# Three edits between a projection and the layer after it: the output bias added on GpSimd, the result added in memory by a DMA, VectorE's layer written out without a loop

## The chip, the cores and the metric

One Trainium2 chip, of which the kernel uses one core. The metric is device time in microseconds (us) for the whole program. Engines are named as in the profile: PE is TensorE (PEld its weight loads), DVE is VectorE, ACT is ScalarE, POOL is GpSimd, SP is SyncE, which here only issues DMAs.

## The reference, cut to what matters

Two graph networks run one after the other over 50000 nodes with 256 features. The first has three attention layers; the second, which this change is about, is one dot-product attention layer. In this cut `x` is already the output of the first.

```python
h = maximum(_layernorm(x), 0.0)
q = (h @ Wq.T + bq).reshape(N, HEAD_DIM, HEADS) * scaling
k = (h @ Wk.T + bk).reshape(N, HEAD_DIM, HEADS)
v = (h @ Wv.T + bv).reshape(N, HEAD_DIM, HEADS)
s = einsum('edh,edh->eh', q[row], k[col])
attn = softmax of s over the edges of each row
out = segment_sum(attn[:, None, :] * v[col], row)
x = x + (out.reshape(N, -1) @ Wo.T + bo)
```

## The kernel before, in words

Nodes stand in 392 blocks of 128 (one per partition), seven blocks to a batch, 56 batches. The program has six stages, each a function with its own instruction stream for each engine: sorting the edges beside a first projection (`sort_and_project`), three attention layers (`gat_layer` twice, `last_gat_layer`), the projection to q, k and v (`project`, tag qkv), and the dot-product layer (`dot_layer`). The change touches the last two; between two stages all engines meet.

**project** (lines 1663 to 1902). For each block, DVE takes the layer norm's statistics (`bn_stats`, L1751; once a batch `bn_aggr`, L1758, and the variance, L1760), ACT takes the root of a batch's variances (L1824), DVE inverts it (`scale`, L1763), ACT writes the normalised and rectified rows (L1832), PE turns them (L1877), ACT copies them back to SBUF (L1742), PE multiplies by the weights of q (256 columns) and of k and v (512 columns) in four matmuls (L1887), and DVE adds the bias while it takes the products out of PSUM (`take`, two instructions, L1778). DVE also multiplies each node's own q and k (L1784) and sums them by head (L1789). SP loads the batch of rows four ahead (L839, L840) and stores q and kv (L1718). The order on each engine is written out by hand: DVE takes the statistics of a batch two batches (14 blocks) ahead, so the variance of batch a+2 comes at the end of DVE's batch a; ACT asks for it in `root(a.plus(2))` after its own batch a. Products have two PSUM buffers, so the products of block n need block n-2 taken.

**dot_layer** (lines 1911 to 2280). POOL gathers the k and v rows of each block's edges from memory (seven indirect DMAs a batch, L1956). Per block, PE spreads q over the edges (L2158), adds up the weighted messages (L2166), turns the mean (L2174), multiplies it by the output weights (L2183, four matmuls) and adds the bias of the output in one more matmul in bf16 over three rows (L2184). DVE multiplies q by the gathered k (L2037), sums by head (L2042), weighs v (L2049), weighs the own row (L2057), makes the mean (L2065), and takes the output product out of PSUM while it adds x (`finish`, L2074); that is six instructions of 256 elements a block, besides 14 a batch for the softmax, the one-hot matrices (L1024) and the places (L2028). The first of a batch is L972. ACT copies small things out of PSUM (L2238, L2245, L1040) and takes the exponential (L966). SP loads q, the own v, the walls and x (`load_x`), and stores the finished rows (`store`). The output product has one PSUM buffer: L2183 of block n waits until `finish` of block n-1 is done (`row_done`).

Every engine runs `over_batches` (L880): a part written out before the loop, a loop whose body holds four batches, and the last four batches written out. In `dot_layer` the loop makes 13 turns. In `sort_and_project` DVE has no loop; its whole program is written out.

Of the kernel before, what the change touches and what calls it, by code (L numbers as in the profile page):

```python
# [102 lines left out]

class Constants:
    def __init__(self, s):

        self.pool_dma = [s.sem(f"pool_dma{i}") for i in range(4)]
        self.pool_count = [0] * 4
        self.crowded = s.sb("crowded", [P, 1], I32)
# [65 lines left out]
def sort_and_project(nc, k, src, dst, graphs, x, table):  # L175
# [10 lines left out]
    with ExitStack() as ctx:  # L186
# [58 lines left out]
        compared, rows_found, listed, asked, passed = (s.sem(n) for n in (  # L245
            "compared", "rows_found", "listed", "asked", "passed"))
        sorted_, dealt, dealt_turned, dealt_taken, flagged, flags_summed, walled, stored = (s.sem(n) for n in (
            "sorted", "dealt", "dealt_turned", "dealt_taken", "flagged", "flags_summed", "walled", "stored"))
        fetched, fetched_before = k.pool_dma[0], k.pool_count[0]
# [47 lines left out]
        def _(pool):  # L297
# [18 lines left out]
            pool.wait_ge(listed, 64)  # L316
# [10 lines left out]
            k.pool_count[0] += 16 * NG * BC * 2  # L327
# [5 lines left out]
            pool.wait_ge(stored, 64)  # L333
# [486 lines left out]
def load_qkv(nc, k, w_qkv, b_qkv):  # L820

    with ExitStack() as ctx:
# [5 lines left out]
        def _(sp):  # L828
            sp.dma_start(k.w_qkv[:], w_qkv.rearrange("(c p) n -> p c n", p=P)).then_inc(loaded, 16)
            sp.dma_start(k.b_qkv_row[:], b_qkv.rearrange("(o n) -> o n", o=1).to_broadcast([P, 3 * F])).then_inc(loaded, 16)  # L830
            sp.wait_ge(loaded, 32)
# [48 lines left out]
def over_batches(eng, first, batch, batches=NBATCH, ring=RG, size=BATCH):  # L880
# [3 lines left out]
    looped = batches // ring - 1  # L884
    with eng.Fori(0, looped) as turn, eng.register() as number:
        for h in range(ring):

            eng.reg_mov(number, turn * ring + h)
            i = eng.snap(number, min_val=0, max_val=looped * ring - 1)
            batch(Batch(turn, h, i, ring, size), ring)  # L890
# [772 lines left out]
def project(nc, k, tag, x, parts, er=None):  # L1663
# [8 lines left out]
    with ExitStack() as ctx:  # L1672
# [11 lines left out]
        own = s.sb("own", [P, F])  # L1684
        (own_product, own_summed, passed, chain, chain_scale, variances, roots, scaled, hid, hid_turned, copied, multiplied, taken) = (
# [21 lines left out]
        def _(sp):  # L1707
            def load(a, last=False):

                sp.wait_ge(hid, a.i * BATCH)  # L1710
                load_nodes(sp, x, xin[:, a.s], a.i, loaded[a.s], last and not padded)
# [8 lines left out]

            for h in range(RP):
                load(batch_of(0, h))
            with sp.Fori(0, turns - 2) as turn:
                for h in range(RP):
                    load(batch_of(turn, h + RP))
                    store(batch_of(turn, h))
            for h in range(2 * RP):
                a = batch_of(turns - 2, h)
                if h < RP:
                    load(a.plus(RP), h == RP - 1)  # L1730
                store(a)
            for q in range(2):
                sp.wait_ge(stored[q], 16 * (NBATCH // 2) * len(parts))

# [12 lines left out]
        def _(dve):  # L1747
# [56 lines left out]
            def batch(a, after):  # L1804
                for b in range(BATCH):
# [7 lines left out]
                    if after >= 2:  # L1813
                        statistics(a.plus(2), b)
# [96 lines left out]
def dot_layer(nc, k, graph, q_table, kv_table, x_in, x_out):  # L1911
# [4 lines left out]
    with ExitStack() as ctx:  # L1916
# [3 lines left out]
        q_rows = s.sb("q_rows", [P, 2, BATCH, QROW])  # L1920
        x_rows = s.sb("x_rows", [P, 2, BATCH, F])
# [17 lines left out]
        x_loaded = [s.sem(f"x_loaded{i}") for i in range(2)]  # L1939
        stored = [s.sem(f"stored{i}") for i in range(2)]  # L1940
# [7 lines left out]
        def _(pool):  # L1948
# [11 lines left out]
            with pool.Fori(0, turns) as turn:  # L1960
                for h in range(RG):
                    gather(Batch(turn, h))
            for h in range(RG):
                k.pool_count[h] += turns * 16 * BATCH

        @block.sync
        def _(sp):
# [9 lines left out]
            def load_x(a):  # L1977

                sp.wait_ge(stored[a.q], a.pairs * 32)
                sp.dma_start(x_rows[:, a.q], x_in[bass.ds(a.i * (BATCH * P), BATCH * P), :].rearrange(  # L1980
                    "(b p) f -> p b f", p=P)).then_inc(x_loaded[a.q], 16)

            def store(a, last=False):
                sp.wait_ge(row_done, (a.i + 1) * BATCH)
                m = TAIL_FULL
                if last:
                    n0 = (NBATCH - 1) * BATCH * P
                    sp.dma_start(x_out[n0:n0 + m * P, :].rearrange("(b p) f -> p b f", p=P),
                                 x_rows[:, a.q, 0:m, :]).then_inc(stored[a.q], 16)
                    sp.dma_start(x_out[n0 + m * P:N, :], x_rows[0:TAIL_REST, a.q, m, :]).then_inc(stored[a.q], 16)  # L1990
                else:
                    v = x_out[bass.ds(a.i * (BATCH * P), BATCH * P), :].rearrange("(b p) f -> p b f", p=P)
                    sp.dma_start(v[:, 0:m, :], x_rows[:, a.q, 0:m, :]).then_inc(stored[a.q], 16)
                    sp.dma_start(v[:, m:BATCH, :], x_rows[:, a.q, m:BATCH, :]).then_inc(stored[a.q], 16)

            def first():
# [6 lines left out]
                load_x(Batch(0, 0))  # L2003
# [4 lines left out]
            def batch(a, after):  # L2008
                if after >= 1:
                    load_x(a.plus(1))  # L2010
# [6 lines left out]
                store(a, after == 0)  # L2017
# [660 lines left out]
```

## Time and profile before

| | us |
|---|---|
| median of 3 runs | 5462.13 (5455.76 to 5465.46) |
| the profiled execution | 5459.3 |
| its span, first to last instruction | 5457.6 |
| PE busy | 5041.5 (92%) |
| DVE busy | 4698.7 (86%) |
| ACT busy | 1975.4 (36%) |
| POOL busy | 1695.5 (31%) |

A line of the profile names the line of the kernel, the engine, the operation, and the tiles out<-in. In a timeline each line has its start and its duration in us; x is the number of instructions merged into it, and a bracket behind it tells how long the engine was idle before it and what ended the wait. "issue" there means that the engine waited for nothing that the profile shows. A DVE instruction's duration runs past the start of the next one, so the rate of a busy DVE is read from start to start. A line of windows gives start:end, the length, then the busy time and the count of instructions of PE, PEld, DVE, ACT and POOL, TensorE's granted clock as a share of its full speed, the mean busy share of the 16 DMA engines and what they moved.

### The profile page before, as it was taken

What the parts mean: (1) busy time and instruction counts of PE and PEld (TensorE: products, weight loads), DVE (VectorE), ACT (ScalarE), POOL (GpSimd) and SP (SyncE); (2) the same over time, 40 slices, a digit from 0 to 9 for tenths busy, and PEclk for the clock granted to TensorE, in tenths of its full rate; (3) what the DMA queues carried; (4) which work ended last, traced back from release to release, by engine and by line L of the source; (5) the groups of instructions that cost most, each with busy time, mean ns of one, the idle gap of its engine ahead of it and who ended that gap; (6) DMA issues with size and microseconds to landing.
All of it is one profiled execution on the core that took longest, in us unless ns stands there. A gap on an engine that the chain in (4) does not pass through costs nothing. (4 is left out here: it accounts for less than half of the span.)

```text
span 5457.6 us, 108793 instructions
## 1 busy us (share of the span) xinstructions
PE 5041.5 (92%) x24194; PEld 3588.1 (66%) x24194; DVE 4698.7 (86%) x14482; ACT 1975.4 (36%) x6836; POOL 1695.5 (31%) x1610
## 2 busy tenths in 40 slices
PE   4999799999899999989999979999999889999999
PEld 3777577777677777756666645555555557666666
DVE  7998699999899999968888867777777679999998
ACT  2565355555455555521111122222222222222222
POOL 0001444444254444445555400000000044344432
PEclk9999799999999999989999989999999989999999
DMA  4666455555445555457777745555555477777775
GB/s 133 208 220 202 128 158 157 158 157 158 134 145 158 157 157 158 154 166 241 241 241 241 226 152 182 172 181 174 178 177 176 157 245 250 247 247 251 251 249 181
DMA packets 927321, 1032.64 MB, mean 189 GB/s; under 512 B 77432, under 2 KB 844320, under 8 KB 927144
## 3 DMA queue, kind: packets, MB, share of 16 engines
q1 hardware_dynamic: 838376, 897.74, 50.7%
q0 software_dynamic: 88768, 133.02, 8.2%
q8 instruction: 52, 0.85, 0.1%
q14 instruction: 125, 1.02, 0.1%
HBM read 743.14 MB, written 418.35 MB: 213 GB/s over the span
## 5 line engine op out<-in xcount | busy, mean ns | idle before, releaser
L1085 POOL DMA_INDIRECT kept_rows<-table,gat_place x784 | 812.7, 1037 | 935.7 <-DVE gat_mean L1167 633.8
L1887 PE MATMUL qkv_product<-w_qkv,qkv_hidden_t 128*128 128x256 f32 (+1 forms) x3136 | 1081.1, 488 | 0.0
L1956 POOL DMA_INDIRECT kept_rows<-kv_table,dot_place x392 | 426.0, 1087 | 1846.7 <-DVE dot_place L2028 1255.0
L1282 PE MATMUL gat_p_next<-kept_w_gat,gat_mean_t 128*128 128x280 f32 x3136 | 881.6, 404 | 0.0
L1887 PEld LDWEIGHTS qkv_product<-w_qkv,qkv_hidden_t 128*128 128x128 f32 x3136 | 565.9, 190 | 232.0 <-issue 188.4
L1282 PEld LDWEIGHTS gat_p_next<-kept_w_gat,gat_mean_t 128*128 128x128 f32 x3136 | 577.8, 190 | 151.1 <-DVE gat_mean_t L1174 41.1
L1778 DVE TENSOR_TENSOR qkv_rows<-qkv_product,b_qkv_row 128x256 f32<-128x256 f32 (+1 forms) x784 | 399.9, 552 | 274.8 <-PE qkv_product L1887 272.0
L1421 POOL DMA_INDIRECT kept_rows<-table,gat_place x392 | 427.2, 1090 | 379.2 <-DVE gat_x_rows L1507 175.0
L1264 PE MATMUL gat_p_sum<-kept_rows,gat_onehot 128*128 128x264 f32 x1568 | 504.7, 404 | 20.0 <-DVE kept_rows L1151 3.1
L1347 ACT COPY gat_out_rows<-gat_p_next 128x264 f32<-128x264 f32 x784 | 296.5, 378 | 606.0 <-PE gat_p_next L1282 606.0
L1338 ACT ACTIVATE gat_mean_t<-gat_p_mean,kept_b_col 128x128 f32<-128x128 f32 x1568 | 494.3, 371 | 52.0 <-PE gat_p_mean L1273 45.5
L696 PE MATMUL order_p_product<-kept_w_gat,order_hidden_t 128*128 128x280 f32 x1568 | 441.1, 405 | 0.6 <-ACT order_hidden_t L654 0.6
L2183 PE MATMUL dot_p_next<-kept_w_o,dot_mean_t 128*128 128x256 f32 x1568 | 411.0, 385 | 14.0 <-DVE dot_x_rows L2074 13.9
L1167 DVE TENSOR_TENSOR gat_mean<-gat_p_sum,kept_rows 128x256 f32<-128x256 f32 x784 | 330.6, 422 | 28.9
L1174 DVE SCALAR_TENSOR_TENSOR gat_mean_t<-gat_mean_t 128x256 f32<-128x256 f32 x784 | 326.7, 417 | 18.8 <-ACT gat_mean_t L1338 3.5
L1590 PE MATMUL gat_p_sum<-kept_rows,gat_onehot 128*128 128x264 f32 x784 | 273.3, 431 | 73.7 <-DVE kept_rows L1493 73.6
L2183 PEld LDWEIGHTS dot_p_next<-kept_w_o,dot_mean_t 128*128 128x128 f32 x1568 | 289.2, 192 | 79.2 <-issue 27.5
L1159 DVE SCALAR_TENSOR_TENSOR kept_rows<-gat_p_sum,kept_rows 128x256 f32<-128x256 f32 x784 | 320.9, 409 | 2.1 <-PE gat_p_sum L1264 2.0
L1151 DVE TENSOR_TENSOR kept_rows<-kept_rows,gat_weight 128x256 f32<-128x256 f32 x784 | 316.7, 405 | 0.0
L1273 PE MATMUL gat_p_mean<-kept_ident,gat_mean 128*128 128x128 f32 x1568 | 310.4, 280 | 1.6 <-ACT gat_mean_t L1338 1.6
L1040 ACT COPY gat_onehot_t<-gat_p_turn 128x512 f32<-128x512 f32 x336 | 178.9, 532 | 357.0 <-PE gat_p_turn L1033 355.1
L1877 PEld LDWEIGHTS qkv_turned<-kept_ident,qkv_hidden 128*128 128x128 f32 x784 | 106.3, 142 | 306.1 <-issue 270.2
(258 smaller groups left out, 9537.6 us busy)
## 6 DMA issues: line engine op xcount, KB each, us to landing
kept_rows<-table SPq DMA_DIRECT2D x168, 896.0 KB, 5.3
table<-gat_out_rows SPq DMA_DIRECT2D x112, 924.0 KB, 4.3
kv_table<-qkv_rows SPq DMA_DIRECT2D x56, 1792.0 KB, 9.4
table<-order_rows_out SPq DMA_DIRECT2D x56, 924.0 KB, 4.3
q_table<-qkv_rows SPq DMA_DIRECT2D x56, 924.0 KB, 4.3
dot_q_rows<-q_table SPq DMA_DIRECT2D x56, 924.0 KB, 9.0
x<-gat_x_rows SPq DMA_DIRECT2D x56, 896.0 KB, 5.0
dot_own_v<-kv_table SPq DMA_DIRECT2D x56, 896.0 KB, 9.8
```

What stands on the lines that cost most here:

```text
L696: last = nc.tensor.matmul(p_product[n % 2][:, 0:WCOLS], hidden_t[:, n % RP, c, :], k.w_gat[:, 0, c, :], start=(c == 0), stop=(c == 1))
L1085: pool.indirect_dma_start(rows[:, a.s, b, 0, :], None, table_in, bass.IndirectOffsetOnAxis(place[:, a.s, b:b + 1], 0), bounds_check=N - 1, ...
L1167: dve.tensor_tensor(mean[:, q], p_sum[q][:, 0:F], rows[:, a.s, b, 1, 0:F], ALU.add).then_inc(averaged, 1)
L1174: dve.scalar_tensor_tensor(out=v, in0=v, scalar=SLOPE_ACT, in1=v, op0=ALU.mult, op1=ALU.max).then_inc(activated, 1)
L1264: nc.tensor.matmul(p_sum[q][:, 0:ROW], hot.rows[:, a.s, b, :], rows[:, a.s, b, 0, :], start=True, stop=True).then_inc(summed, 1)
L1282: last = nc.tensor.matmul(p_next[q][:, 0:WCOLS], mean_t[:, ring(a, b), c, :], k.w_gat[:, layer + 1, c, :], start=(c == 0), stop=(c == 1))
L1338: last = nc.scalar.activation(mean_t[:, ring(a, b), c, :], p_mean[:, c * P:(c + 1) * P], ACT.Identity, bias=k.b_col[:, layer, c:c + 1])
L1421: pool.indirect_dma_start(rows[:, a.s, b, 0, :], None, table_in, bass.IndirectOffsetOnAxis(place[:, a.s, b:b + 1], 0), bounds_check=N - 1, ...
L1778: last = dve.tensor_tensor(rows[m][:, a.q, b, 0:cols], product[m][r][:, 0:cols], bias, ALU.add)
L1887: last = nc.tensor.matmul(product[m][out][:, 0:cols], hidden_t[:, r, c, :], w[:, c, :], start=(c == 0), stop=(c == 1))
L1956: pool.indirect_dma_start(rows[:, a.s, b, 0:KV], None, kv_table, bass.IndirectOffsetOnAxis(place[:, a.s, b:b + 1], 0), bounds_check=N - 1, ...
L2183: nc.tensor.matmul(p_next[:, 0:F], mean_t[:, ring(a, b), c, :], k.w_o[:, c, :], start=(c == 0), stop=False)
```

## The change

In `project`, POOL gets a stream of its own: once a batch it adds the output bias `b_o` (loaded by SP into all partitions, one more load in `load_qkv`) to the batch of input rows that SP has loaded for the layer norm, into a ring of two buffers, and SP stores the sum to the output tensor. DVE takes statistics 19 blocks ahead, not 14. In `dot_layer`, `load_x` and the bias matmul are gone. The output product is copied from PSUM by ACT (`finish`, now on ACT, into a ring of four buffers), and POOL stores it with a DMA that adds to what stands in the output tensor; that store stands in POOL's queue behind the gathers of the batch four ahead. DVE's program of the layer has no loop (`loop=False`): all 56 batches are written out. The q rows take the place of a buffer that is free by then, and two semaphores of the sort now come from a shared set.

```diff
-def over_batches(eng, first, batch, batches=NBATCH, ring=RG, size=BATCH):
+def over_batches(eng, first, batch, batches=NBATCH, ring=RG, size=BATCH, loop=True):
...
-    looped = batches // ring - 1
+    looped = batches // ring - 1 if loop else 0
...
 def project(...):
             def load(a, last=False):
                 sp.wait_ge(hid, a.i * BATCH)
+                sp.sem_inc(passed, 1)
+                sp.wait_ge(added, a.i + 1)
                 load_nodes(sp, x, xin[:, a.s], a.i, loaded[a.s], last and not padded)
+            def store_more(a, last=False):
+                sp.wait_ge(added, a.i + (RP + 1))
...
+                    sp.dma_start(v[:, 0:m, :], x_rows[:, a.q, 0:m, :]).then_inc(more_stored[a.q], 16)
+                    sp.dma_start(v[:, m:BATCH, :], x_rows[:, a.q, m:BATCH, :]).then_inc(more_stored[a.q], 16)
...
                     load(batch_of(turn, h + RP))
+                    store_more(batch_of(turn, h))
                     store(batch_of(turn, h))
...
+            def add_more(a):
+                pool.wait_ge(loaded[a.s], (a.round + 1) * 32)
+                pool.wait_ge(more_stored[a.q], a.pairs * 32)
+                pool.tensor_tensor(x_rows[:, a.q], xin[:, a.s], more.unsqueeze(1).to_broadcast([P, BATCH, F]),
+                                   ALU.add).then_inc(added, 1)
...
+                for b in range(5):
+                    statistics(batch_of(0, 2), b)
                 scale(batch_of(0, 0))
...
-                    if after >= 2:
-                        statistics(a.plus(2), b)
+                    ahead(statistics, a.plus(2), b, 5, after - 2)
...
 def dot_layer(...):
+            def store(a, last=False):
+                pool.wait_ge(row_done, (a.i + 1) * BATCH)
...
+                    pool.dma_start(v[:, 0:m, :], out_rows[:, a.s, 0:m, :], accum_op=ALU.add).then_inc(stored[a.s], 16)
+                    pool.dma_start(v[:, m:BATCH, :], out_rows[:, a.s, m:BATCH, :], accum_op=ALU.add).then_inc(stored[a.s], 16)
+            def batch(a, after):
+                if after >= RG:
+                    gather(a.plus(RG))
+                store(a, after == 0)
...
-                    finish(a, b)
-            over_batches(dve, first, batch)
+            over_batches(dve, first, batch, loop=False)
...
-                nc.tensor.matmul(p_next[:, 0:F], k.ones_b[0:3, :], k.bias_parts[:],
-                                 start=False, stop=True).then_inc(product, 1)
...
+            def finish(a, b):
+                n, _ = a.n(b)
+                act.wait_ge(product, n + TURNS)
+                if b == 0:
+                    act.wait_ge(stored[a.s], a.round * 32)
+                nc.scalar.copy(out_rows[:, a.s, b, :], p_next[:, 0:F]).then_inc(row_done, 1)
...
                     ahead(copy_own, a.plus(2), b, 5, after - 2)
+                    finish(a, b)
```

## Rows read from the trace of the kernel before

**Rows 1.** Windows, the last two stages: length, engines' busy us, PEclk, DMA share, GB/s.

```profile
3170.00:4360.00 1190.00, 1115.76 (x3920) 661.37 (x3920) 878.68 (x2520) 340.34 (x841) 0.00 (x0) 0.99 0.52 173
4360.00:5457.00 1097.00, 1030.06 (x5040) 736.47 (x5040) 1006.92 (x3136) 278.83 (x953) 425.99 (x392) 0.97 0.72 240
```

**Rows 2.** Timeline of DVE in the dot layer: start, duration, instruction, idle before.

```profile
4427.31 1.08 DVE L1024 TENSOR_TENSOR dot_onehot<-kept_iota,kept_local 128x896 f32<-128x896 f32 x1
...
4754.61 0.27 DVE L972 TENSOR_TENSOR dot_with_own<-dot_powers 56x128 f32<-56x128 f32 x1
...
4772.39 0.27 DVE L972 TENSOR_TENSOR dot_with_own<-dot_powers 56x128 f32<-56x128 f32 x1
...
4789.84 0.40 DVE L2074 TENSOR_TENSOR dot_x_rows<-dot_p_next,dot_x_rows 128x256 f32<-128x256 f32 x1
4793.09 0.28 DVE L972 TENSOR_TENSOR dot_with_own<-dot_powers 56x128 f32<-56x128 f32 x1 [2.85 <-issue]
...
4802.61 0.40 DVE L2074 TENSOR_TENSOR dot_x_rows<-dot_p_next,dot_x_rows 128x256 f32<-128x256 f32 x1
4802.94 0.40 DVE L2049 TENSOR_TENSOR kept_rows<-kept_rows,dot_weight 128x256 f32<-128x256 f32 x1
```

**Rows 3.** Waits, dot layer from 4420 to 5400: total us, times, longest us.

```profile
DVE dot_with_own L972 <- issue: 36.1, 12, 3.5
```

**Rows 4.** Tile view of the one-hot matrices: durations in ns, first and last start.

```profile
L1024 DVE TENSOR_TENSOR dot_onehot<-kept_iota,kept_local x56: 1080/1081/1086, 4367.2 to 5382.5; 128x896 f32<-128x896 f32 x56
```

**Rows 5.** Timeline of PE in the dot layer, over one batch.

```profile
4797.18 0.28 PE L2184 MATMUL dot_p_next<-kept_bias_parts,kept_ones_b 3*128 3x256 bf16 x1
4797.38 0.39 PE L989 MATMUL dot_p_soft<-kept_ident,dot_powers 56*128 56x56 f32 x3
...
4814.95 0.28 PE L2184 MATMUL dot_p_next<-kept_bias_parts,kept_ones_b 3*128 3x256 bf16 x1
```

**Rows 6.** Waits, qkv projection from 3300 to 4200.

```profile
ACT qkv_rstd L1824 <- DVE qkv_rstd L1760: 335.1, 43, 7.8
...
DVE qkv_rows L1778 <- PE qkv_product L1887: 204.1, 258, 1.4
...
PE qkv_turned L1877 <- ACT qkv_hidden L1832: 44.2, 43, 1.3
```

**Rows 7.** Timeline of PE in the qkv projection: one batch, from stall to stall.

```profile
3606.22 0.43 PE L1877 MATMUL qkv_turned<-kept_ident,qkv_hidden 128*128 128x128 f32 x2 [1.27 <-ACT qkv_hidden L1832]
...
3609.16 0.38 PE L1877 MATMUL qkv_turned<-kept_ident,qkv_hidden 128*128 128x128 f32 x2
...
3611.96 0.38 PE L1877 MATMUL qkv_turned<-kept_ident,qkv_hidden 128*128 128x128 f32 x2
...
3627.07 0.43 PE L1877 MATMUL qkv_turned<-kept_ident,qkv_hidden 128*128 128x128 f32 x2 [0.95 <-ACT qkv_hidden L1832]
```

**Rows 8.** Windows, DVE's program without a loop in the first stage; columns as rows 1.

```profile
60.00:420.00 360.00, 342.43 (x1708) 259.70 (x1709) 343.92 (x1268) 211.43 (x867) 0.00 (x0) 1.00 0.63 206
```

**Rows 9.** Groups of instructions: count, busy us, mean ns, idle before.

```profile
L1778 DVE TENSOR_TENSOR qkv_rows<-qkv_product,b_qkv_row 128x256 f32<-128x256 f32 (+1 forms) x784 | 399.9, 552 | 274.8 <-PE qkv_product L1887 272.0 <-issue 2.8
...
L2245 ACT COPY dot_mean_t<-dot_p_mean 128x256 f32<-128x256 f32 x392 | 146.5, 374 | 409.3 <-PE dot_p_mean L2174 409.3
...
L309 POOL MEMSET order_window<- 128x3072 f32 x1 | 2.7, 2659 | 0.0
```

**Rows 10.** DMA, dot layer 4420 to 5400: packets, MB, share of 16 engines.

```profile
q1 hardware_dynamic: 193804, 195.34, 60.7%
q0 software_dynamic: 29120, 47.64, 13.9%
...
out<-dot_x_rows SPq DMA_DIRECT2D x52, 256.0 KB, 3.8
```

**Rows 11.** DMA issues of the whole run: KB each, us to landing.

```profile
walls<-order_both POOLq DMA_DIRECT2D x2, 385.5 KB, 5.1
```

**Rows 12.** Timeline of DVE, start of the qkv projection.

```profile
3178.65 2.38 DVE L1751 BATCH_NORM_STATS2 qkv_stats<-qkv_xin 128x6 f32<-128x256 f32 x7
```

More of the change, by code:

```diff
@@ L108, in __init__ @@
         self.pool_count = [0] * 4
+        self.out_dma = [s.sem(f"out_dma{i}") for i in range(RING_OUT)]
         self.crowded = s.sb("crowded", [P, 1], I32)
@@ L877, in ahead @@
         one(a.plus(1), b + d - a.size)
-def over_batches(eng, first, batch, batches=NBATCH, ring=RG, size=BATCH):
+def over_batches(eng, first, batch, batches=NBATCH, ring=RG, size=BATCH, loop=True):
     first()
-    looped = batches // ring - 1
[L885 to L890, printed above, removed]
+    looped = batches // ring - 1 if loop else 0
+    if loop:
+        with eng.Fori(0, looped) as turn, eng.register() as number:
+            for h in range(ring):
+                eng.reg_mov(number, turn * ring + h)
+                i = eng.snap(number, min_val=0, max_val=looped * ring - 1)
+                batch(Batch(turn, h, i, ring, size), ring)
     left = batches - looped * ring
@@ L1730, in _ @@
                     load(a.plus(RP), h == RP - 1)
+                store_more(a, h == 2 * RP - 1)
                 store(a)
             for q in range(2):
+                sp.wait_ge(more_stored[q], 32 * (NBATCH // 2))
                 sp.wait_ge(stored[q], 16 * (NBATCH // 2) * len(parts))
+        @block.gpsimd
+        def _(pool):
+            def add_more(a):
[3 more added lines that the diff above has]
+                                   ALU.add).then_inc(added, 1)
+            pool.sem_inc(added, RP)
+            with pool.Fori(0, turns) as turn:
+                for h in range(RP):
+                    add_more(batch_of(turn, h))
         def copy(eng, a, b):
@@ L1938, in dot_layer @@
         q_loaded = [s.sem(f"q_loaded{i}") for i in range(2)]
[L1939 to L1940 removed]
+        stored = k.out_dma
         block = ctx.enter_context(nc.Block())
@@ L2016, in batch @@
                     soft.load_walls(sp, a.plus(RG))
-                store(a, after == 0)
             over_batches(sp, first, batch)
-            for q in range(2):
-                sp.wait_ge(stored[q], 32 * (NBATCH // 2))
         @block.vector
@@ L2182, in multiply @@
                 for c in range(2):
-                    nc.tensor.matmul(p_next[:, 0:F], mean_t[:, ring(a, b), c, :], k.w_o[:, c, :], start=(c == 0), stop=False)
-                nc.tensor.matmul(p_next[:, 0:F], k.ones_b[0:3, :], k.bias_parts[:],
-                                 start=False, stop=True).then_inc(product, 1)
+                    last = nc.tensor.matmul(p_next[:, 0:F], mean_t[:, ring(a, b), c, :], k.w_o[:, c, :],
+                                            start=(c == 0), stop=(c == 1))
+                last.then_inc(product, 1)
             def first():
```

92 lines of the change are left out of this document (47 added, 45 removed).

## The prediction, made before the changed kernel was run

> **What bounds the kernel now.** I read the windows by stage first. The qkv projection and the dot layer take 1190 and 1097 us of the 5457.6 us span; the other four stages keep their code and, I assume, their time. In the projection PE is busy 94%, DVE 74%. In the dot layer PE and DVE are both at 92 to 94% [rows 1]. So the two stages need different arguments.
>
> In the dot layer I then read DVE's timeline from one L972 to the next, because L972 is the first instruction of a batch. A batch takes 17.78 us (4754.61 to 4772.39), but the one that ends at a loop turn takes 20.70 us: DVE finishes L2074 at 4789.84 and starts L972 at 4793.09 without anything to wait for [rows 2]. The view of waits has this 12 times, 36.1 us in all, once between any two of the 13 turns [rows 3]. From the first to the last one-hot matrix of the loop there are 51 batches in 5382.5 - 4427.3 = 955.2 us, 18.73 us each [rows 2, 4]; 51 x 17.78 = 906.8, so the turns cost 48.4 us, the 36.1 and what PE loses behind them.
>
> What sets the 17.78? DVE's instructions follow each other without a gap, 0.33 us from start to start for 256 elements [rows 2]. PE's batch, from one L2184 to the same one of the next batch, is 17.77 us and shows no gap either [rows 5]. Both engines are full; taking work from one alone would bring nothing.
>
> In the projection I followed PE. A block takes 2.80 us, so seven take 19.60, but a batch takes 20.85: at each batch PE stands still for ACT's hidden rows [rows 7]. The waits lead one step back: 43 times ACT stands 7.8 us in its root, waiting for DVE's variance, and 43 times PE then waits for ACT [rows 6]. The variance comes at the end of DVE's batch while ACT, running ahead of PE, asks for it blocks earlier.
>
> **The change part by part.** *The loop.* Without turns there is no branch, and the 48.4 us go. That written-out code keeps DVE fed is borne out by the first stage, where DVE's program has no loop: it is busy 343.9 of 360 us [rows 8]. Forecast -48.4, bounds 0 and -48.4.
>
> *Finish and bias matmul.* DVE loses seven instructions a batch, 7 x 0.33 = 2.31: 17.78 becomes 15.47. PE loses seven L2184; from its start to the next matmul's is 0.20 us [rows 5], so 17.77 becomes 16.37. PE is the bound, with 0.9 us of room on DVE. That is 1.40 x 51 = 71.4 us, and 28 x 0.20 = 5.6 us for the last four batches, where PE is also ahead of the others: -77. ACT gets 392 copies of a product from PSUM, 0.374 us each by the nearest row [rows 9], 2.6 us a batch beside 279 us in 1097 [rows 1]: hidden. They stand on a ring, though: L2183 of a block waits for the copy of the block before. Between the two PE has L2174, L2166 and L2158 to run, six of a block's ten matmuls of like size: of 16.37 / 7 = 2.34 us a block that is some 1.4 us for a copy of 0.4. ACT's exponential now stands behind `finish`, so DVE's L972 starts a batch later than before by up to a copy; the 0.9 us of room covers it. If it did not, DVE would be the bound, at most 0.9 us a batch, 46 us.
>
> *The store on POOL.* It waits for `row_done` with the next batch's gathers queued behind it. Those are released by DVE's next batch, a block later, and POOL is busy 426 of 1097 us [rows 1], 7.6 us a batch; two more issues fit. SP loses a wait. x is no longer loaded, the store reads the output as well. The layer's DMAs take 60.7 + 13.9% of 980 us [rows 10], at 18.73 a batch 13.97 us a batch. On the hardware queue 195.34 MB take 594.9 us, 3.05 us per MB, so the load of x (0.917 MB) and the plain store cost 2.79 us each. No row has an adding transfer. Lower bound: a plain store, need 11.2 us. Upper: three streams, 8.4, need 16.8 us, 0.4 above PE's batch, +23 us. I take two streams, 14.0 of 16.37 us: nothing on the path.
>
> The trace has no adding DMA to hold against a page. The Trainium skill, Collectives: The Full Stack, "The bandwidth ceiling", says an adding step is half as fast as a copy because it reads two sources; by that the store would need 5.6 us and the batch 14.0, an estimate that leaves the sum as it is.
>
> *Statistics earlier.* The variance of batch a+2 comes at DVE's block 1 of batch a, ACT's root asks after block 6: ACT's wait goes, and with it PE's stall. 20.85 - 19.60 = 1.25 us, 54 times: -67.5. What is late next? DVE, which now waits for PE 204.1 us in 43 batches [rows 6], 4.7 each, 3.5 after the gain. SP's load must now land some nine blocks before its rows are normalised; it is asked for over four blocks (11 us) before its statistics. The start takes five more statistics, 2.38 / 7 = 0.34 us each [rows 12]: +1.7. One more load in `load_qkv`: +0.5.
>
> *The add on POOL.* 1792 elements per partition. The one row is a memset of 3072 in 2.66 us [rows 9], 0.87 ns per element and stream: 1.55 us for one stream, 4.66 for three. Alone it is hidden; POOL is idle there [rows 1]. The question is what it does to DVE. Lower bound nothing. Upper: an instruction of DVE that reads two tiles in SBUF (L1784, one a block) waits for the whole add, 4.66 us. Before PE stands, the block's idle (4.7 / 7 = 0.67 us) and the second product buffer (2.80 less a take of 2 x 0.55 [rows 9], 1.70) absorb 2.4; so 2.3 us a batch, 127 us. I take two streams, 3.1 us, met half-way, 1.6: absorbed, and +0.2 us a batch for the blocks with the variance: +11. SP's two stores a batch add 0.917 MB to a stage at DMA share 0.52: hidden.
>
> No row shows POOL and DVE at work on SBUF together. The Trainium skill speaks against this part: SBUF — State Buffer, "Who interferes with whom", has POOL and DVE share a port pair that one holds for a whole instruction, and GPSIMD Engine Reference, "Elementwise — side-by-side cycle accounting", gives 4497 ns for an add of 2048; scaled, an estimate of 3.9 us, at worst 1.6 us a batch or 87 us instead of 11.
>
> *The end.* The last store goes from SP (3.8 us to landing [rows 10]) to POOL (5.1 for 385 KB [rows 11]), adds in memory, and is two issues long: +3, bounds 0 and +8.
>
> Sum: -48.4 - 77 - 67.5 + 1.7 + 0.5 + 11 + 3 = -176.7. From the profiled execution's 5459.3 us that is 5282.6; the median of the runs is 2.8 us above that execution, so **5285 us**.
>
> **The rivals.** *A, POOL's add holds DVE.* For: L1784 comes every 2.8 us, a longer add always meets one. Against: 2.4 us of it cost nothing. At half of the upper bound, 63 instead of 11 us: 5337.
>
> *B, the written-out code stalls as the loop did.* The change would not do what it says. For: DVE's stall has no row that says what it waits for, so it could come back elsewhere in the code. Against: [rows 8]. All 48.4 us stay: 5333.
>
> *C, the adding store fills the DMAs.* Three streams: 5308, and gathers land later behind it on POOL's queue; twice that, 5331.
>
> *D, slower than before.* The adding store handles its rows one after another: 896 rows over 16 engines are 56 rows each. The gains are 176.7 us, 3.2 a batch, so a batch must reach 19.6 us before all is lost; less the 8.4 us of other traffic that leaves 11.2 us, 0.20 us a row. At 0.4 us a row the batch is 30.8 us and the kernel about 6080 us. For: no row has such a transfer. Against: 1 KB rows of a plain transfer go 56 in 2.79 us, 0.05 us each; D wants four times that.
>
> **How the numbers follow.** Forecast 0.61, with a range of its own. Its lower end has no hold (-11), an end at 0 (-3), the start of the dot layer without the load of x (0.917 MB, -2.8, a gain that the sum leaves out) and the 6.4 us by which the lowest run lies under the median: 5262. Its upper end has the third stream of the store: 5308. A has 0.15, B 0.07, C 0.11, D 0.05; 0.01 for the rest. The range 5262 to 5345 takes in A, B and C at their prices and leaves out D and A's far end. Of all cases only D ends slower: faster by over 0.2% 0.93, within 0.2% (about what a measurement of this kernel can tell from no change) 0.02, slower 0.05.
>
> **What would show it.** Right: L972 every 16.4 us without an issue row; PE without a gap in the dot layer, DVE with some 0.9 us a batch of idle; L1877 every 19.6 us a batch, no wait of L1824; DMA share about 0.85. Wrong: L1784 lasting or delayed by microseconds and PE then waiting for L1778 (A); gaps of some 3 us before DVE instructions (B); L2037 or `finish` waiting for a DMA (C, D).

## The result: 5245 us, and the profile after

| | us |
|---|---|
| median after, 4 runs | 5245.47 (5240.44 to 5246.41) |
| median before, beside it, 4 runs | 5460.01 (5455.76 to 5465.46) |
| ratio | 0.9605, 95% interval 0.9588 to 0.9621 |
| predicted | 5285 (5262 to 5345) |
| profiled execution of after | 5240.44, span 5238.8 |

The direction was right and the size was not: the change gave 214.5 us where the sum had 176.7, and the time lies 17 us under the low end of the range. The spans of the two traces differ by 218.8 us. In them, the projection's matmuls of the product run from 3184.5 to 4352.6 before and from 3183.7 to 4307.9 after: 1168.1 and 1124.2 us, so 44 us come from there; the steps for that stage had 54. From that point to the end of the span it was 1105.0 us and is 930.9: 174 us from the dot layer, for which the sum had 122. The miss is in the dot layer.

Windows of after, with the columns of [rows 1]: 700 us inside the dot layer, and 900 us inside the projection.

```profile
4400.00:5100.00 700.00, 700.00 (x3769) 592.34 (x3768) 699.88 (x2224) 322.67 (x1090) 497.48 (x408) 1.00 0.96 243
3300.00:4200.00 900.00, 881.65 (x3130) 529.86 (x3129) 796.50 (x2005) 281.80 (x670) 180.02 (x45) 1.00 0.70 229
```

In the dot layer PE and DVE are now both busy without a gap, at full clock, with the DMA engines at 0.96. DVE's timeline of after, its first instruction of three batches in a row (L979 is L972 of [rows 2]):

```profile
4694.30 0.27 DVE L979 TENSOR_TENSOR dot_with_own<-dot_powers 56x128 f32<-56x128 f32 x1
4709.73 0.27 DVE L979 TENSOR_TENSOR dot_with_own<-dot_powers 56x128 f32<-56x128 f32 x1
4725.15 0.27 DVE L979 TENSOR_TENSOR dot_with_own<-dot_powers 56x128 f32<-56x128 f32 x1
```

A batch takes 15.43 us, and behind the first two none takes longer: the rows [2.85 <-issue] of [rows 2, 3] are gone. The prediction had 15.47 for DVE, which is met, and 16.37 for PE, which would have been the bound and is not. So PE gained 17.77 - 15.43 = 2.34 us a batch or more, not 1.40. Where that lies is seen from PE's timelines, one block of before and one of after (of the weight loads, PEld, two are shown here; they are read further down):

```profile
4760.38 1.03 PE L2183 MATMUL dot_p_next<-kept_w_o,dot_mean_t 128*128 128x256 f32 x4
4761.33 0.09 PEld L2184 LDWEIGHTS dot_p_next<-kept_bias_parts,kept_ones_b 3*128 3x128 bf16 x1 [0.33 <-issue]
4761.34 0.28 PE L2184 MATMUL dot_p_next<-kept_bias_parts,kept_ones_b 3*128 3x256 bf16 x1
4761.54 0.20 PEld L2174 LDWEIGHTS dot_p_mean<-kept_ident,dot_mean 128*128 128x128 f32 x2
4761.55 0.44 PE L2174 MATMUL dot_p_mean<-kept_ident,dot_mean 128*128 128x128 f32 x2
4761.82 0.61 PE L2166 MATMUL dot_p_sum<-kept_rows,dot_onehot 128*128 128x264 f32 x2
```

```profile
4714.45 1.03 PE L2214 MATMUL dot_p_next<-kept_w_o,dot_mean_t 128*128 128x256 f32 x4
4715.31 0.38 PE L2205 MATMUL dot_p_mean<-kept_ident,dot_mean 128*128 128x128 f32 x2
4715.53 0.61 PE L2197 MATMUL dot_p_sum<-kept_rows,dot_onehot 128*128 128x264 f32 x2
```

From start to start the bias matmul L2184 had 0.21 us for itself. But the same product L2183 (now L2214) took 0.96 us ahead of it and takes 0.86 ahead of the transposes, and the transposes L2174 (L2205) took 0.27 behind it and take 0.22. So L2184 cost 0.21 + 0.10 + 0.05 = 0.36 us in this block; 2.34 / 7 is 0.33 a block over the batch.

In the projection PE no longer stands still at each batch, ACT's root no longer waits (L1866, once L1824 in [rows 6], is not in the view), but DVE holds others up. Waits of after from 3300 to 4200:

```profile
DVE qkv_rows L1819 <- PE qkv_product L1929: 79.7, 129, 0.8
ACT qkv_hidden L1874 <- DVE qkv_shift L1808: 48.0, 38, 2.2
PE qkv_product L1929 <- DVE qkv_rows L1819: 17.4, 21, 1.2
```

DVE's own waiting for PE fell from 204.1 us [rows 6] to 79.7. What filled it, in the timeline of after and in its groups (L1825 is the multiplication L1784 of the prediction):

```profile
3606.00 3.97 POOL L1768 TENSOR_TENSOR kept_rows<-qkv_xin,b_o_row 128x1792 f32<-128x1792 f32 x1 [17.17 <-DMA out<-kept_rows]
3606.17 4.07 DVE L1825 TENSOR_TENSOR qkv_own<-qkv_rows 128x256 f32<-128x256 f32 x1
```

```profile
L1768 POOL TENSOR_TENSOR kept_rows<-qkv_xin,b_o_row 128x1792 f32<-128x1792 f32 x56 | 224.3, 4006 | 937.1 <-DMA out<-kept_rows 873.6 <-DMA qkv_xin<-x 63.5
L1825 DVE TENSOR_TENSOR qkv_own<-qkv_rows 128x256 f32<-128x256 f32 x392 | 289.5, 739 | 13.6
```

POOL's add takes 4.0 us, and a multiplication that starts behind it ends just after it, 0.27 us later: it takes 4.07 us and not 0.43. L1784 was at 425 ns on average before and L1825 is at 739: (739 - 425) x 392 = 123 us of DVE, 2.2 us an add. The sentence of the Trainium skill that spoke against this part (SBUF — State Buffer, "Who interferes with whom") describes what these rows show, and the 3.9 us scaled from GPSIMD Engine Reference, "Elementwise — side-by-side cycle accounting", is the measured 4.0.

At the end, ACT's last copy finishes at 5224.04 and the span ends 14.8 us later; before, DVE's last L2074 finished at 5450.18 and the span 7.4 us later. The end costs 7.4 us. The two stores are issued one after the other on POOL:

```profile
5224.78 1.52 POOL L2008 DMA_DIRECT2D out<-dot_out_rows  x1 [8.65 <-ACT dot_out_rows L2283]
5225.68 1.49 POOL L2010 DMA_DIRECT2D out<-dot_out_rows  x1
```

### The profile page after: what moved, and what is told of

The parts are those of the page before. It is cut to its first block and busy times, and to the rows that moved or that the text cites. A ratio compares the mean times of both kernels' runs of the same rounds, so it can differ in the third digit from the quotient of the medians.

```text
span 5238.8 us, 107088 instructions
## 1 busy us (share of the span) xinstructions
PE 4876.1 (93%) x23802; PEld 3584.3 (68%) x23802; DVE 4676.3 (89%) x14090; ACT 2112.3 (40%) x7228; POOL 2105.4 (40%) x1778
## 5 line engine op out<-in xcount | busy, mean ns | idle before, releaser
L1768 POOL TENSOR_TENSOR kept_rows<-qkv_xin,b_o_row 128x1792 f32<-128x1792 f32 x56 | 224.3, 4006 | 937.1 <-DMA out<-kept_rows 873.6
L1997 POOL DMA_INDIRECT kept_rows<-kv_table,dot_place x392 | 448.4, 1144 | 248.9 <-DVE dot_mean L2105 107.6
L1819 DVE TENSOR_TENSOR qkv_rows<-qkv_product,b_qkv_row 128x256 f32<-128x256 f32 (+1 forms) x784 | 398.8, 550 | 120.4 <-PE qkv_product L1929 117.0
L1783 ACT COPY qkv_hidden_t<-qkv_turned 128x256 f32<-128x256 f32 x392 | 146.2, 373 | 713.8 <-PE qkv_turned L1919 713.8
L2214 PE MATMUL dot_p_next<-kept_w_o,dot_mean_t 128*128 128x256 f32 x1568 | 403.6, 380 | 1.2 <-ACT dot_out_rows L2283 1.2
L2214 PEld LDWEIGHTS dot_p_next<-kept_w_o,dot_mean_t 128*128 128x128 f32 x1568 | 296.5, 190 | 50.2 <-issue 5.6
```

The costliest lines, as they stand in the source:

```text
L1819: last = dve.tensor_tensor(rows[m][:, a.q, b, 0:cols], product[m][r][:, 0:cols], bias, ALU.add)
L1997: pool.indirect_dma_start(rows[:, a.s, b, 0:KV], None, kv_table, bass.IndirectOffsetOnAxis(place[:, a.s, b:b + 1], 0), bounds_check=N - 1, ...
L2214: last = nc.tensor.matmul(p_next[:, 0:F], mean_t[:, ring(a, b), c, :], k.w_o[:, c, :], start=(c == 0), stop=(c == 1))
```

## The experiments

Two theories could explain the 52 us that the dot layer gave beyond the sum. **Mine after the result:** the removed bias matmul cost PE 0.33 us a block. **The rival:** it cost 0.20 as predicted, and the rest came with DVE's `finish`, for which PE used to wait unseen. Then each other step was measured by itself.

### The bias matmul put back

```diff
-                    last = nc.tensor.matmul(p_next[:, 0:F], mean_t[:, ring(a, b), c, :], k.w_o[:, c, :],
-                                            start=(c == 0), stop=(c == 1))
-                last.then_inc(product, 1)
+                    nc.tensor.matmul(p_next[:, 0:F], mean_t[:, ring(a, b), c, :], k.w_o[:, c, :],
+                                     start=(c == 0), stop=False)
+                nc.tensor.matmul(p_next[:, 0:F], k.ones_b[0:3, :], k.bias_parts[:],
+                                 start=False, stop=True).then_inc(product, 1)
```

> The kernel after, with the matmul of three bias rows put back behind L2214 on PE (POOL still adds the bias as well, so the output holds it twice). It measures what that matmul costs PE. My theory: a block pays 0.33 us for it, its own 0.20 and what its neighbours lose around it; the batch goes from 15.43 to 17.77 us and the time to 5245 + 51 x 2.34 + 28 x 0.33 = 5374 us. The prediction's price, 0.20 a block: batch 16.83, 5245 + 71 + 6 = 5322 us; then the other 0.94 us a batch came from somewhere else, DVE's finish above all.

Measured: 5375.23 us (5370.66 to 5379.31), 130 us above after. A batch is 17.76 us again, PE is full and DVE has room:

```profile
4400.00:5100.00 700.00, 700.00 (x3548) 519.49 (x3547) 618.68 (x1937) 292.91 (x946) 432.28 (x356) 1.00 0.84 212
```

Of the 174 us of the dot layer the loop has 45.5 (below), and the matmul alone is worth the rest (130 us by this run, 128.5 left); the rival falls. The run shows one thing more: with `finish` on ACT and the bias on PE, nothing of the step is left, since 5461 less the 45.5 us of the loop (below) and the projection's 44, with the end's 7.4 added, is 5379, above the 5375 measured by 4 us. Taking work from DVE alone brought nothing, as the prediction said.

### The same matmul with 128 rows

The edit is the one above, with this as its last matmul:

```diff
+                nc.tensor.matmul(p_next[:, 0:F], k.ones_b[:], k.ones_b[:].unsqueeze(1).to_broadcast([P, 2, P]),
+                                 start=False, stop=True).then_inc(product, 1)
```

> As the run before it, but the bf16 matmul reads 128 rows and not 3 (all ones times all ones, so the output has 128 added to it). It tells whether what the neighbours lose comes with the few rows or with the type. In the kernel before, a block whose L2183 is followed by the 56-row f32 matmul L989 also loses 0.10 us ahead of it. Few rows are the cause: 0.20 us or a little less a block, batch up to 16.83, 5285 to 5322 us. The type is the cause: as with 3 rows, batch 17.77, 5374 us.

Measured: 5287.38 us (5283.05 to 5291.73), 42 us above after: 42 / (7 x 55) = 0.11 us a block, a third of the 3-row form. The timeline of PE, with the two weight loads beside the matmul:

```profile
4742.04 1.03 PE L2214 MATMUL dot_p_next<-kept_w_o,dot_mean_t 128*128 128x256 f32 x4
4742.69 0.10 PEld L2216 LDWEIGHTS dot_p_next<-kept_ones_b 128*128 128x128 bf16 x1
4742.90 0.27 PE L2216 MATMUL dot_p_next<-kept_ones_b 128*128 128x256 bf16 x1
4742.90 0.25 PEld L2205 LDWEIGHTS dot_p_mean<-kept_ident,dot_mean 128*128 128x128 f32 x2
4743.01 0.38 PE L2205 MATMUL dot_p_mean<-kept_ident,dot_mean 128*128 128x128 f32 x2
4743.23 0.61 PE L2197 MATMUL dot_p_sum<-kept_rows,dot_onehot 128*128 128x264 f32 x2
```

The product takes 0.86 us ahead of it and the transposes 0.22 behind it, as if it were not there, and it has 0.11 for itself. So the price came with the few rows and not with the type.

The weight loads tell where the time goes. With 128 rows the load stands 0.21 us ahead of its matmul, while the product before still runs, and the next load 0.11 us ahead of its own. With 3 rows, in the block of before shown first, both loads start only with their matmuls (4761.33 for 4761.34, 4761.54 for 4761.55), and the load unit stood idle for 0.33 us ahead of the first. A load of 0.09 us, one of 0.10 and the 0.11 of the matmul make 0.30 of the 0.33 us, an estimate from these rows. Why a load over few rows does not run ahead no run shows. After has one such place left a batch, with f32: L996 reads 56 rows, and the product ahead of it starts 0.95 us before it (4712.01 to 4712.96), not 0.86; the expectation put this place into the kernel before, where L2184 stands between the two:

```profile
4712.01 1.03 PE L2214 MATMUL dot_p_next<-kept_w_o,dot_mean_t 128*128 128x256 f32 x4
4712.96 0.39 PE L996 MATMUL dot_p_soft<-kept_ident,dot_powers 56*128 56x56 f32 x3
```

### Less work on one of the two engines

For DVE, the weighing of a block takes 4 of each head's columns:

```diff
-                v = rows[:, a.s, b, F:KV].rearrange("p (h d) -> p h d", h=HEADS)
+                v = rows[:, a.s, b, F:KV].rearrange("p (h d) -> p h d", h=HEADS)[:, :, 0:HD // 8]
...
-                dve.tensor_tensor(v, v, w.unsqueeze(2).to_broadcast([P, HEADS, HD]), ALU.mult).then_inc(messages, 1)
+                dve.tensor_tensor(v, v, w.unsqueeze(2).to_broadcast([P, HEADS, HD // 8]), ALU.mult).then_inc(messages, 1)
```

> The kernel after, with DVE's seven weighings of a batch (L2089) cut from 256 to 32 elements (so most of the messages go unweighted): about 0.2 us less on DVE a block, 1.4 us a batch. PE and DVE are equally full at 15.43 us a batch (my theory): the time stays within 5 us of 5245. DVE alone is the bound and PE follows it with room: up to 51 x 1.4 = 71 us less, 5174 us.

For PE, the output product takes one half of its sum:

```diff
-                for c in range(2):
+                for c in range(1):
                     last = nc.tensor.matmul(p_next[:, 0:F], mean_t[:, ring(a, b), c, :], k.w_o[:, c, :],
-                                            start=(c == 0), stop=(c == 1))
+                                            start=(c == 0), stop=True)
```

> The kernel after, with only the first half of the output product on PE (L2214 runs for one c of two, so the output lacks half of the sum): 0.43 us less on PE a block, 3.0 us a batch. DVE is as full as PE at 15.43 us (my theory): the time in the loop stays, only the last batches shorten, 5230 to 5245 us. PE alone is the bound, with DVE's own need well under 15.43: up to 51 x 3.0 = 153 us less; with the 0.9 us of room that the prediction gave DVE, 46 us less, 5199 us.

Measured: 5244.21 us (5238.54 to 5249.98) with less on DVE, 5239.72 us (5236.89 to 5241.89) with less on PE; the first is the time of after, the second 6 us less, as expected of the last batches. Windows of the two, in this order:

```profile
4400.00:5100.00 700.00, 700.00 (x3779) 593.13 (x3778) 649.54 (x2229) 322.53 (x1092) 460.02 (x411) 1.00 0.96 246
```

```profile
4400.00:5100.00 700.00, 639.18 (x3131) 452.50 (x3129) 699.88 (x2221) 326.23 (x1089) 498.59 (x410) 1.00 0.97 245
```

The engine that was left alone stays full, at 15.38 us a batch for PE and 15.43 for DVE. These are the two needs after the change: PE's is 0.99 us under the predicted 16.37, which is 7 x 0.14, the part of L2184 that lay in its neighbours.

### The loop

Loop put back into after:

```diff
-            over_batches(dve, first, batch, loop=False)
+            over_batches(dve, first, batch)
```

> The kernel after, with DVE's loop in the last layer put back (13 turns of four batches) and nothing else changed. My theory, and the prediction's step: 12 turns at which DVE stands still, 4.0 us each as in the kernel before: 5245 + 48 = 5293 us. If the stall was not the loop's, but followed from what DVE waited for in the kernel before (finish, the load of x): no stall, 5245 us.

Loop taken from before, the prediction's first step alone (`over_batches` gets its parameter `loop` as in the change):

```diff
-            over_batches(dve, first, batch)
+            over_batches(dve, first, batch, loop=False)
```

> The kernel before, with DVE's loop in the last layer written out and nothing else changed: the prediction's first step alone. Its price was 48.4 us: 5461 - 48 = 5413 us. If only DVE's own 36.1 us of standing still go and PE gains nothing beyond: 5425 us. If the stall comes back elsewhere in written-out code: 5461 us.

Measured: 5413.69 us (5412.79 to 5415.17) without the loop in before, 45.5 us under the 5459.21 of before beside it; 48.4 were predicted, and a batch without turns takes 17.85 us there, not 17.78, which is 3.6 us in 51. But 5324.14 us (5317.80 to 5333.95) with the loop in after, 79 us above it, where 48 were expected. So the loop costs more in the changed kernel. The waits of that run show it: the same 12 turns, 5.2 us each and not 3.0 [rows 3]. What had changed around the turns was the adding store, so a third run has the loop with plain stores:

```diff
-                    pool.dma_start(v[:, 0:m, :], out_rows[:, a.s, 0:m, :], accum_op=ALU.add).then_inc(stored[a.s], 16)
+                    pool.dma_start(v[:, 0:m, :], out_rows[:, a.s, 0:m, :]).then_inc(stored[a.s], 16)
```

(and so the other three stores).

> The kernel after, with DVE's loop put back and the last layer's stores not adding (the output lacks x and the bias). With the loop and the adding store the turn cost 79 us, 5.2 us of standing still each, against 3.0 in the kernel before. Theory: the loop's first instructions are fetched by DMA, and the adding store, which raises the DMA share to 0.96, makes that slower. Then the stall is 3 us again here: 5243 + 48 = 5291 us. If the stall's length has nothing to do with the DMA engines: 5243 + 79 = 5322 us.

Measured: 5285.08 us (5283.90 to 5287.19), 42 us above the plain store without a loop (5243.34, below). The waits, of the loop with adding stores and of the loop with plain ones:

```profile
DVE dot_with_own L979 <- issue: 62.3, 12, 5.3
```

```profile
DVE dot_with_own L979 <- issue: 36.6, 12, 3.2
```

The stall's length follows the adding store. The queue that brings instructions shows what the turns fetch: from 4400 to 5100, after without the loop and then with it,

```profile
q14 instruction: 23, 0.19, 0.1%
```

```profile
q14 instruction: 53, 0.43, 0.1%
```

Less than half as many packets where the code is written out, though there is more of it: in a loop the body is fetched again at each turn. The traces also time this queue's packets one by one. At each of the 36 turns of before and of the two runs with a loop, one packet of 8 KB moves while DVE stands, and DVE goes on 1.7 to 1.8 us after that packet has ended. It starts 0.6 to 1.5 us into the stall in before, 0.8 to 1.2 with plain stores and 3.0 to 3.2 with adding ones. So DVE waits for its instructions, and the longer stall is a packet that starts later. That it starts later because the DMA engines are busier is argued: their share is 0.70 with plain stores and 0.89 with adding ones. The Trainium skill (Runtime: NRT & Kernel Launch, "Instruction fetch mechanics") says that a taken branch out of the fetched window waits for a DMA fetch of its target. The stall and the packets agree.

### The statistics, with POOL's add as it is

```diff
-                for b in range(5):
-                    statistics(batch_of(0, 2), b)
...
-                    ahead(statistics, a.plus(2), b, 5, after - 2)
+                    if after >= 2:
+                        statistics(a.plus(2), b)
```

> The kernel after, with the statistics 14 blocks ahead again as in the kernel before; POOL's add stays. The prediction's price of this step is 67.5 us less 1.7 for the start: 5245 + 66 = 5311 us, if POOL's hold on DVE costs the same with and without PE's stall. If PE's stall at each batch hides the hold, only the difference between the two projections is lost, 1168 - 1124 = 44 us: 5289 us.

Measured: 5449.97 us (5441.84 to 5456.86), 205 us above after and all but the time of before; both expectations are missed by far. The projection takes 1333.4 us (3187.0 to 4520.4). One batch in its timeline, PE, ACT, POOL and DVE:

```profile
3611.06 3.97 POOL L1768 TENSOR_TENSOR kept_rows<-qkv_xin,b_o_row 128x1792 f32<-128x1792 f32 x1 [19.85 <-DMA out<-kept_rows]
...
3611.56 1.02 DVE L1819 TENSOR_TENSOR qkv_rows<-qkv_product,b_qkv_row 128x256 f32<-128x256 f32 x2 [0.66 <-PE qkv_product L1928]
...
3612.62 2.70 DVE L1825 TENSOR_TENSOR qkv_own<-qkv_rows 128x256 f32<-128x256 f32 x1
...
3618.46 0.17 DVE L1801 TENSOR_SCALAR qkv_rstd<-qkv_mv 128x7 f32<-128x7 f32 x1
...
3618.66 0.21 ACT L1865 ACTIVATE qkv_rstd<-qkv_rstd 128x7 f32<-128x7 f32 x1 [9.31 <-DVE qkv_rstd L1801]
...
3619.59 0.69 PE L1918 MATMUL qkv_turned<-kept_ident,qkv_hidden 128*128 128x128 f32 x2 [2.46 <-ACT qkv_hidden L1873]
3620.06 4.11 PE L1928 MATMUL qkv_product<-w_qkv,qkv_hidden_t 128*128 128x256 f32 x8
3624.01 0.38 PE L1918 MATMUL qkv_turned<-kept_ident,qkv_hidden 128*128 128x128 f32 x2
```

The hold falls into the last blocks of the batch, where the next variance L1801 is due. ACT's root already waited for that [rows 6], so the hold reaches PE: it stands 2.46 us, not the 1.27 of [rows 7]. Then it also runs at the lower of its two clocks, 1.2 GHz, for part of the next block: the product at 3620.06 takes 4.11 us where one at full clock takes 2.75. From 3620 to 3624.2 the granted clock is 0.66 on average, part of it at 1.2 and part at 2.4 GHz, after the idle 2.46 us; over the 900 us from 3300 it is 0.93, and 1.00 in after and before. The same L1819 that runs beside the add, 1.02 us long, reads one operand in PSUM and is not held.

```profile
3620.00:3624.20 4.20, 4.20 (x12) 2.56 (x11) 1.27 (x5) 1.73 (x5) 0.00 (x0) 0.66 1.00 345
```

### POOL's add, shortened and cut up

```diff
-                pool.tensor_tensor(x_rows[:, a.q], xin[:, a.s], more.unsqueeze(1).to_broadcast([P, BATCH, F]),
-                                   ALU.add).then_inc(added, 1)
+                pool.tensor_tensor(x_rows[:, a.q, 0, 0:32], xin[:, a.s, 0, 0:32], more[:, 0:32],
+                                   ALU.add).then_inc(added, 1)
```

> The kernel after, with POOL's add cut from 1792 to 32 elements (the rest of what SP stores is stale, so the output is wrong by that); every wait and every DMA stays. My theory: the 3.98 us add holds DVE's L1825 and costs the projection some 24 us (1124 us against the 1168 - 67.5 + 1.7 = 1102 without a hold): 5221 us, and L1825 takes 0.43 us again. The prediction's price was 11 us: 5234 us. No cost at all, the missing 24 us being the start or the stores: 5245 us.

Measured: 5217.77 us (5215.55 to 5220.98), 27.7 us under after. The projection takes 1097.8 us (3186.7 to 4284.5), PE is busy 900.00 of 900 us, and L1825 is back at 425 ns. That is the hold's price. Against the projection of before it gives the price of the statistics without a hold: 1168.1 - 1097.8 = 70.3 us.

The same work in seven pieces:

```diff
-                pool.tensor_tensor(x_rows[:, a.q], xin[:, a.s], more.unsqueeze(1).to_broadcast([P, BATCH, F]),
-                                   ALU.add).then_inc(added, 1)
+                for b in range(BATCH):
+                    add = pool.tensor_tensor(x_rows[:, a.q, b], xin[:, a.s, b], more, ALU.add)
+                add.then_inc(added, 1)
```

> The kernel after, with POOL's add of 1792 elements cut into seven of 256 (the same work). My theory: DVE's L1825 is held until the running instruction of POOL ends, so the longest hold falls from 4 us to about 0.6, which fits into the idle time of DVE's blocks: as with the short add, 5218 to 5222 us. If POOL's traffic slows DVE whatever the length of its instructions, the total stays: 5245 us.

Measured: 5218.18 us (5215.14 to 5219.07), ratio to before 0.9556, interval 0.9543 to 0.9569. It does all the work of the kernel after, and it is faster than both. Its groups:

```profile
L1769 POOL TENSOR_TENSOR kept_rows<-qkv_xin,b_o_row 128x256 f32<-128x256 f32 x392 | 281.9, 753 | 855.4 <-DMA out<-kept_rows 790.3 <-DMA qkv_xin<-x 65.0
...
L1826 DVE TENSOR_TENSOR qkv_own<-qkv_rows 128x256 f32<-128x256 f32 x392 | 187.1, 477 | 13.6
```

POOL is busy longer, 281.9 us and not 224.3, and yet costs nothing: a hold is now about a piece of 0.75 us at most. DVE's longest multiplication takes 1.00 us, not 4.23, and the average is 477 ns.

The seven pieces with the statistics 14 ahead (both edits above):

> The statistics 14 blocks ahead as in the kernel before, and POOL's add in seven pieces. With the whole add the statistics at 14 cost 205 us. Theory: the 4 us hold falls into the batch's last statistics and delays the variance for which ACT already waits; with short holds the price is that of PE's stall alone, 70 us (1168 us of projection against 1098 with the short add): 5218 + 70 = 5288 us, up to 5300 as short holds also meet these statistics. If the 205 us come from SP's queue, in which stores and loads now wait for POOL: 5420 us or more.

Measured: 5301.26 us (5295.89 to 5302.55), 83 us above the seven pieces alone, 1 us above the upper end of what was expected of short holds. So of the 205 us that the old order cost with the whole add, the hold's length made about 122; SP's queue has no such part. By the groups of the two runs with the statistics 14 ahead, PE waits 74 us longer for ACT's rows with the whole add (172.5 for 98.5) and its matmuls of the stage take 73 us longer (1307.8 for 1235.2), at a granted clock of 0.93 and not 1.00: about half of what the long hold costs there comes by the clock.

### The adding store made plain

The edit is the one shown under the loop, without the loop.

> The kernel after, with the last layer's stores from POOL no longer adding (the output lacks x and the bias). My theory: in the loop nothing changes, since PE and DVE set the 15.43 us, but the DMA share falls from 0.96 to about 0.72, which prices the adding; after the last store 2 to 5 us are won: 5240 to 5243 us. If the nearly full DMA engines already cost the loop something: more than 10 us, under 5235 us.

Measured: 5243.34 us (5235.65 to 5247.48), 2 us under after, inside the spread of the runs. Its window:

```profile
4400.00:5100.00 700.00, 700.00 (x3766) 592.50 (x3765) 699.88 (x2224) 321.87 (x1091) 444.52 (x410) 1.00 0.74 244
```

The same 15.43 us a batch at a DMA share of 0.74, not 0.96. By these shares the adding costs the DMA engines 0.22 x 15.43 = 3.4 us a batch: the need is 14.8 us of 15.43. Nothing in the loop waits for it, but little room is left. The prediction had 11.2 for a plain store (0.74 x 15.43 = 11.4 measured) and took 14.0 with the adding. The plain store was estimated at 2.79 us in the prediction, so the adding one takes about 2.79 + 3.4 = 6.2, 2.2 times as long. The Trainium skill (Collectives: The Full Stack, "The bandwidth ceiling") has an adding step at half the rate of a copy. The two runs agree roughly; they also show POOL's queue with 67290 packets for the same bytes from 4400 to 5100, and 37026 with the plain store. POOL pays too, 1.63 and 1.95 us to issue the two stores and not 0.93 and 0.77:

```profile
L2015 POOL DMA_DIRECT2D out<-dot_out_rows x55 | 107.1, 1948 | 0.0
L2014 POOL DMA_DIRECT2D out<-dot_out_rows x55 | 89.6, 1628 | 89.2 <-ACT dot_out_rows L2283 59.7 <-issue 29.6
```

```profile
L2012 POOL DMA_DIRECT2D out<-dot_out_rows x55 | 51.2, 931 | 85.5 <-ACT dot_out_rows L2281 85.5
L2013 POOL DMA_DIRECT2D out<-dot_out_rows x55 | 42.6, 774 | 0.0
```

## Why the prediction was wrong in size

| step | predicted, us | measured, us | by |
|---|---|---|---|
| loop | -48.4 | -45.5 | the loop taken from before |
| finish and bias matmul | -77 | -130 | the bias matmul put back |
| statistics, with start and load | -65.3 | -70.3 | the projection with the short add |
| POOL's add | +11 | +27.7 | the short add |
| adding store in the loop | 0 | 0 to 2 | the plain store |
| end | +3 | +7.4 | the two ends of the traces |
| start of the dot layer | 0 | -2.3 | from the first one-hot matrix to the fifth: 60.1 before [rows 2, 4], 57.8 after; 58.2 to 61.2 in the other runs of the changed kernel, so not told from 0 |
| sum | -176.7 | -213 | -214.5 in all |

**The step that failed is PE's price of L2184.** The prediction took the distance from its start to the next matmul's, 0.20 us [rows 5], for its whole cost; it was 0.33 a block, and by the run the step is worth 53 us more: all of the miss in the dot layer, and more than the whole miss of 38. From it followed the wrong bound: PE at 16.37 with 0.9 us of room on DVE, where the two are at 15.38 and 15.43. Not even a bound of the range stood for it; its low end only took small terms away. That the miss was 38 and not 53 us is luck: the loop, POOL's add and the end erred the other way, by 2.9, 16.7 and 4.4 us. The trace of before held the answer. The block shown above has L2183, two products of 256 columns, at 0.96 us to the next start, while in the same block the two matmuls of 264 columns, L2166 at 4761.82 (above) and L2158, each have 0.45 us to the next start:

```profile
4762.27 0.61 PE L2158 MATMUL dot_p_q<-dot_q_rows,dot_onehot_t 128*128 128x264 f32 x2
4762.71 0.59 PE L2183 MATMUL dot_p_next<-kept_w_o,dot_mean_t 128*128 128x256 f32 x2
```

Twice 0.45, for 256 columns and not 264, is 0.87: the 0.10 that L2183 has above it belonged to L2184.

**The argument that both engines are full was right**, and it is what made the miss large: bias and `finish` together gave 130 us, `finish` alone nothing, and less on either engine afterwards gives nothing.

**The loop's step was right** (45.5 against 48.4), its place too. (L2074 starts at 4789.84, it does not finish then as the prediction has it; the 2.85 us of [rows 2] count from its end at 4790.24.) That the same loop would have cost 79 us in the changed kernel was not seen; the written-out code was worth more in it than the sum credits.

**The statistics' step was right in size** (70.3 against 65.3) **and wrong as a term that can be added.** With the hold in place it is worth 205 us, without it 70. The prediction asked what the hold does to DVE, not what it would do if the variance were still late. Rival A's mechanism was met, at 27.7 us: more than the 11 in the sum, less than the 63 of the rival. The add was longer than the two streams that were taken (4.0 us and not 3.1), and L1825 loses 2.2 us on average, not 1.6; most of that was absorbed by the block's idle and the second product buffer, as worked out: 27.7 / 56 = 0.5 us a batch reaches PE.

**The rivals.** B did not come: no stall in written-out code. C did not: with the adding store the DMA engines need 14.8 us of a batch, between the two streams that were taken and the three of the rival. The store hides, though with PE at 15.43 and not 16.37 the DMA engines had 0.6 us to spare and not 1.6. D did not: about 6.2 us for an adding store, not 22.

**The end** was 7.4 us, near its bound of 8. The two issues on POOL take 1.5 us each, and from the last packet of the store to the end of the span it is 7.1 us, 7.8 with the plain store from POOL and 4.0 in the kernel before, so this part came with POOL's queue and not with the adding; what POOL does in it no row shows.

## What to carry to other kernels

Price a removed instruction from the start of the one before it to the start of the one behind it, and hold both neighbours against the same work elsewhere in the trace: what an instruction costs its neighbours stands in their rows. Where two engines are equally full, a change must relieve both, and a third engine's long instruction that blocks one of them is better cut into pieces that fit its idle time. Terms that meet on one path (here a late variance and a hold on the engine that makes it) are to be summed along that path, not apart.

## What the runs showed of the hardware that was not expected

- A matmul of few rows between matmuls of 128 rows costs more than one of 128 rows: 0.33 us a block with 3 rows and 0.11 with 128, bf16 and 256 columns in both. Its weight load, and the next one, start only with their matmuls and not 0.21 and 0.11 us ahead. Part of the price is seen at its neighbours, 0.10 us ahead and 0.05 behind; 56 rows in f32 also cost 0.09 ahead.
- At a loop turn DVE stood 3.0 us with the DMA engines 0.70 to 0.74 busy, and 5.2 us with adding stores, at 0.89 (0.96 in the kernel without turns). Each time one packet of instructions moved in the stall, and DVE went on 1.7 to 1.8 us after it.
- POOL's add held DVE's multiplication of two SBUF operands for up to 4.2 us, but not the addition beside it that reads PSUM; seven adds of 0.75 us cost the kernel nothing, one of 4.0 us cost 27.7 us, or 122 us more where the held engine was late already.
- An adding store from POOL took the DMA engines about 2.2 times a plain one's time, an estimate from the two shares, and POOL 1.63 and 1.95 us to issue and not 0.93 and 0.77.
